# Attention scores of two units in one pass of TensorE, each in its half of the contraction rows

## The chip, the core and the metric

The kernel runs on one core of one Trainium2 chip. The metric is device time in microseconds (us): the median of several executions. Of the engines, PE is TensorE (matmuls and transposes, which write to PSUM), ACT is ScalarE, DVE is VectorE, POOL is GpSimd, and SP issues DMAs.

## What is computed

Two layers over x of 32 batch rows x 128 positions x 256 features. Each layer is a gated cross attention with 16 heads of depth 16 over a context of 128 positions (layer 1 with a key mask and a causal mask), and then a gated mixture of 8 experts with two experts for each token.

```python
x = x + tanh(g_xattn[0]) * L0_xattn(layernorm(x), ctx, ctx, ...)      # 16 heads of depth 16
x = x + tanh(g_ffn[0])   * L0_ffn(layernorm(x), ...)                  # 8 experts, top 2
x = x + tanh(g_xattn[1]) * L1_xattn(layernorm(x), ctx, ctx, mask, ...)
x = x + tanh(g_ffn[1])   * L1_ffn(layernorm(x), ...)

# attention, for each batch row b and head h:
scores = einsum('bhqd,bhkd->bhqk', q, k) / sqrt(16)
out    = einsum('bhqk,bhkd->bhqd', softmax(scores), v)
```

## The kernel before

Each engine runs a program of its own, and semaphores order them. The four stages follow each other: attention of layer 0, its experts, attention of layer 1, its experts. The change touches the attention.

**Units and steps.** A unit is four heads of one batch row: 128 queries by 4 x 128 keys, one PSUM bank of 512 columns. A batch row has 4 units, a layer has NU = 128. Four batch rows are a group, so a group is 16 steps. Every engine walks the same steps s from -8 to 147, and in each it does its share of several units that are at different stages:

- PE (`pe_attention`, line 461) in step s: transposes of the exponentials of unit s (L469), scores of unit s + 4 (through the helper `three`, L408 to L410, and in layer 1 the mask matmul L487), then whatever the step has of other work, and last the values of unit s - 2 (L552, four tiles of 128 rows by 32 columns, each a matmul that shows as two in the trace).
- ACT (`act_attention`) in step s: every fourth step the copy of the outputs OB to OS (L688); the exponentials of unit s + 2, four of 128 columns (L695); the copy of the transposed exponentials of unit s (L702); then the copies of projections, turns and logits of this step.
- DVE (`dve_attention`, line 1083) in step s: the (negated) row maximum of unit s + 3 (L1091); every fourth step the normalisation of a batch row's output (L1095, L1101); then the low parts ("rests") of what PE projected in step s - 1 (`dve_rests`: L858 turns, L864 and L866 queries, L874 and L876 keys), and then norms, statistics and the routing of tokens.

**Precision.** Operands are split in a high and a low part of type fp32r; `three` does high x high, high x low and low x high.

**The scores' operands.** QR holds the queries of a group with 8 heads x 16 features in the 128 contraction rows (m picks which 8 heads). KX holds the keys of a batch row (double buffered) block by block: for head h only rows 16h to 16h + 15 are not zero. A unit's four heads thus have keys in only half of the rows: the units with even i (z = 0) in rows 0 to 63, those with odd i (z = 1) in rows 64 to 127. The kernel before multiplies all 128 rows. The key blocks are written by 8 DMAs for each batch row (`sp_keys`, L1441), issued in step 4b - 8.

**Banks.** There are 8 PSUM banks. Scores use three in turn (SB_[i % 3]); transposes use two (PTB); values one (OB). All other work of the attention (turns x, projections q, k, v, transposes lt, logits lg, ranks rk) takes turns in one bank, BK, in layer 0, and in two, BK and BO_, in layer 1. `uses_bk` lists the uses in order of the steps, and each use waits until the one before (two before in layer 1) has been read out. In layer 0, BO_ holds the output projection (L510 transposes, then matmuls).

**Where the other work stands** (step modulo 16): keys of the next group 0 and 2, ranks 2, turns 6 and 7 (L423), queries 8 and 9, values 10 and 11, transposes for the router 13 and 14 (L525), logits 15 (L533). The output transposes (L494) are in steps 2, 6, 10 and 14. The ranks are L539 and L540. These places come from the tuples X0, Q0, K0, V0 (line 127).

Of the kernel before, what the change touches and what calls it, by code (L numbers as in the profile page):

```python
# [18 lines left out]
G = 4  # L19
# [104 lines left out]
PARTS = [Part(g, 0, G) for g in range(NG - 1)] + [Part(NG - 1, 0, G - 1), Part(NG - 1, G - 1, G)]  # L124
NU = 4 * B
FIRST, LAST = -8, 148
X0, Q0, K0, V0 = (6, 7), (8, 9), (0, 2), (10, 11)


def grp(s, k):  # L130
# [5 lines left out]
def bat(s, k):  # L136
    b, m = divmod(s - k, 4)
    return b if m == 0 and 0 <= b < B else None


def program(nc, A):
    ctx = ExitStack()
    with ctx:
        def sb(name, shape, dt=F32):
            return ctx.enter_context(nc.sbuf_tensor(name, shape, dt))

        def mark(name, keys, step=1):
            return Mark(ctx.enter_context(nc.semaphore(name)), keys, step)
# [15 lines left out]
        QR = sb("QR", [128, 2, 2, 2, 512], F32R)  # L164
# [6 lines left out]
        MK = sb("MK", [128, 2, G, 128], F32R)  # L171
        IR = sb("IR", [128, 128], F32R)
# [39 lines left out]
        KX = KXR[:, :].rearrange("p (r z m h k) -> p r z m h k", r=2, z=2, m=2, h=8)  # L212
# [25 lines left out]
        SB_, PTB, OB, BK, BO_, HBK, YB, XB = PS[0:3], PS[3:5], PS[5], PS[6], PS[7], PS[0:4], PS[4:6], PS[6:8]  # L238
# [24 lines left out]
        d_k = [mark(f"d_k{r}", [(L, b, h) for L, b in bats if b % 2 == r for h in range(8)], 16) for r in range(2)]  # L263
# [11 lines left out]
        s_th, s_bq, s_ir, s_va = (mark(n, [0]) for n in ("s_th", "s_bq", "s_ir", "s_va"))  # L275
# [7 lines left out]
        m_s, m_t, m_av = (mark(n, units) for n in ("m_s", "m_t", "m_av"))  # L283
# [4 lines left out]
        v_mx, a_p, a_pt = (mark(n, units) for n in ("v_mx", "a_p", "a_pt"))  # L288
        a_xt, v_xt, a_q, v_q, a_k, v_k, a_v = (mark(n, gt2) for n in ("a_xt", "v_xt", "a_q", "v_q", "a_k", "v_k", "a_v"))
# [5 lines left out]
        p_mf, v_mk = mark("p_mf", range(NG)), mark("v_mk", range(NG))  # L295
# [110 lines left out]
        def three(e, o, left, right, first, done):  # L406
            (wh, wl), (xh, xl) = left, right
            e.matmul(o, wh, xh, start=first, stop=False)  # L408
            e.matmul(o, wh, xl, start=False, stop=False)  # L409
            return e.matmul(o, wl, xh, start=False, stop=done)  # L410
# [15 lines left out]
        def pe_query(e, w, L, g, m):  # L426
            w.wait_ge(*s_wl[L, 0])
            w.wait_ge(*v_xt[L, g, 1])
            pe_proj(e, L, place[L, "q", g, m], 0, XT, m).then_inc(*m_q(L, g, m))

        def pe_key(e, w, L, g, m):
            w.wait_ge(*s_wl[L, 1])
            w.wait_ge(*ct_low(L, g))
            pe_proj(e, L, place[L, "k", g, m], 1, CT, m).then_inc(*m_k(L, g, m))

        def pe_value(e, w, L, g, h):
# [5 lines left out]
                                (WR[:, 2, 0, t], WR[:, 2, 1, t]), t == 0, t == 1)  # L442
            ins.then_inc(*m_v(L, g, h))

        def pe_first(e, w, L):

            if L == 0:
                w.wait_ge(*s_kz[0, 0])
                for n in range(WARM):
                    e.matmul(PTB[1][:, :], KXR[:, 0:128], KXR[:, 0:512], start=True, stop=True)  # L450
            for m in range(2):
                pe_key(e, w, L, 0, m)
            for h in range(2):
                pe_value(e, w, L, 0, h)
            for t in range(2):
                pe_turn(e, w, L, 0, t)
            for m in range(2):
                w.wait_ge(*v_k[L, 0, m])
                pe_query(e, w, L, 0, m)

        def pe_attention(e, w, L):
            pe_first(e, w, L)
            for s in range(FIRST, LAST):
                if 0 <= s < NU:
                    i, bank = s, pt_place["p", s]
                    w.wait_ge(*a_p[L, i])
                    turn_free(w, L, "p", i)
                    for h in range(4):
                        ins = e.transpose(bank[:, h * 128:(h + 1) * 128], PB[:, i % 3, h], ident)  # L469
                    ins.then_inc(*m_t(L, i))  # L470
                if 0 <= s + 4 < NU:
                    i = s + 4
                    b, m, z = i // 4, (i // 2) % 2, i % 2
                    g, j, bank = b // G, b % G, SB_[i % 3]
                    w.wait_ge(*v_q[L, g, 1])
                    if i < 2:
                        w.wait_ge(*a_v[L, 0, i])
                    w.wait_ge(*d_k[b % 2][L, b, 7])
                    if i >= 3:
                        w.wait_ge(*a_p[L, i - 3])  # L480
                    js = slice(j * 128, j * 128 + 128)
                    kh, kl = (KX[:, b % 2, p, m, 4 * z:4 * z + 4, :].rearrange("p h k -> p (h k)") for p in range(2))
                    ins = three(e, bank[:, :], (QR[:, g % 2, 0, m, js], QR[:, g % 2, 1, m, js]), (kh, kl), True, L == 0)
                    if L == 1:
                        w.wait_ge(*v_mk[g])
                        w.wait_ge(*s_ir[0])
                        ins = e.matmul(bank[:, :], IR[:, :], MK[:, g % 2, j:j + 1, :].to_broadcast([128, 4, 128]), start=False, stop=True)  # L487
                    ins.then_inc(*m_s(L, i))
                if (b := bat(s, 6)) is not None:
                    bank = pt_place["o", b]  # L490
                    w.wait_ge(*a_o[L, b])
                    turn_free(w, L, "o", b)
                    for n in range(4):
                        ins = e.transpose(bank[:, n * 128:(n + 1) * 128], OS[:, n * 128:(n + 1) * 128], ident)  # L494
# [6 lines left out]
                if L == 0 and s == 1:  # L501
                    w.wait_ge(*s_bo[0])
                    for t in range(2):
                        ins = e.matmul(BO_[:, 0:D], ON[:, 0, t * 128:(t + 1) * 128], WS[:, 3, t], start=t == 0, stop=t == 1)
                    ins.then_inc(*s_bomm(0))
                if L == 0 and (b := bat(s, 8)) is not None:
                    w.wait_ge(*v_on[0, b])
                    w.wait_ge(*(v_xup[0, b - 1] if b else s_bov[0]))
                    for t in range(2):
                        ins = e.transpose(BO_[:, t * 128:(t + 1) * 128], ON[:, b % 2, t * 128:(t + 1) * 128], ident)  # L510
                    ins.then_inc(*m_ot(b))
                if L == 0 and (b := bat(s, 10)) is not None:
                    w.wait_ge(*v_ot[b])
                    w.wait_ge(*s_wl[0, 3])
                    for t in range(2):
                        ins = three(e, BO_[:, 0:D], (OT[:, b % 2, 0, t, :], OT[:, b % 2, 1, t, :]), (WR[:, 3, 0, t], WR[:, 3, 1, t]), t == 0, t == 1)
                    ins.then_inc(*m_op(b))
                for p in PARTS:
                    k = (L,) + p.key
                    for t in range(2):  # L520
                        if s == p.lt[t]:
                            w.wait_ge(*v_xr[k])
                            bank_free(w, L, "lt", p.key, t)
                            for j in range(p.lo, p.hi):
                                ins = e.transpose(place[L, "lt", p.key, t][:, j * 128:(j + 1) * 128], xr(p.g)[:, 0, j, t * 128:(t + 1) * 128], ident)  # L525
                            ins.then_inc(*m_lt(*k, t))
                    if s == p.e1:
# [3 lines left out]
                        for j in range(p.lo, p.hi):  # L531
                            for t in range(2):
                                ins = e.matmul(place[L, "lg", p.key][:, j * E:(j + 1) * E], LT[:, t, j * 128:(j + 1) * 128], rw[:, L, t, :], start=t == 0, stop=t == 1)  # L533
# [7 lines left out]
                if 0 <= s - 2 < NU:  # L541
                    i = s - 2
                    b, m, z = i // 4, (i // 2) % 2, i % 2
                    g, j = b // G, b % G
                    v = (2 * g + j // 2) % 3
                    w.wait_ge(*a_pt[L, i])
                    w.wait_ge(*a_v[L, g, j // 2])
                    if i % 4 == 0 and b:
                        w.wait_ge(*a_o[L, b - 1])
                    for h in range(4):  # L550
                        hh = 4 * (i % 4) + h
                        ins = e.matmul(OB[32 * h:32 * h + 32, (i % 4) * 128:(i % 4) * 128 + 128], VA[:, v, j % 2, hh * 17:hh * 17 + 32],  # L552
                                       PT[:, i % 3, h], start=True, stop=True)
                    ins.then_inc(*m_av(L, i))

        def pe_turn_x(e, w, L, i):
            bank = XB[i % 2]
# [1061 lines left out]
```

## Time and profile before

| | us |
|---|---|
| median of 3 runs | 1714.6 (1713.11 to 1717.35) |
| the profiled run | 1715.98 |
| its span, first to last instruction | 1714.1 |
| attention of layer 0, its steady part | 44 to 368 |
| attention of layer 1, its steady part | 962 to 1290 |
| experts | 430 to 900, and from about 1330 on |

A row of a timeline gives start and duration in us; matmuls are pipelined, so the distance of two starts and not the duration is what a matmul costs. In square brackets stands the idle time of the engine ahead of the row and what ended it.

### The profile page before, as it was taken

How to read it: one execution, taken by the hardware profiler on the slowest of the kernel's cores; microseconds unless marked ns; L12 is line 12 of the kernel's file. 1: busy time of each engine (PE TensorE's matmuls, PEld its weight loads, DVE VectorE, ACT ScalarE, POOL GpSimd, SP SyncE). 2: the span in 40 equal slices, each digit the busy share in tenths (PEclk: the TensorE clock that was granted, in tenths of full speed). 3: DMA queues.
4: the chain of work that ended last, by engine and by line, in shares of the span. 5: the costliest groups of instructions: out<-in, count | busy, mean ns of one | idle time of the engine just before them, and what ended most of it. 6: DMA issues, size and time to landing. Idle time of an engine off the chain costs nothing.

```text
span 1714.1 us, 37051 instructions
## 1 busy us (share of the span) xinstructions
PE 1572.6 (92%) x12712; PEld 1388.5 (81%) x12712; DVE 1197.6 (70%) x2843; ACT 1233.8 (72%) x2859; POOL 827.8 (48%) x888
## 2 busy tenths in 40 slices
PE   6999999993999999999995999999994699999996
PEld 4777777772899999999994776676673699999996
DVE  4666777756587777777775778888866667666664
ACT  3887877771788888888872787777782577777774
POOL 3124443434366565655653113333323477777775
PEclk8999999995899999999997999999996799999999
DMA  3222222133877778778752223332231688887883
GB/s 108 50 51 74 72 73 75 51 87 101 252 226 232 224 232 230 224 233 229 226 178 79 72 81 102 98 102 82 80 92 60 200 231 230 225 241 218 232 235 98
DMA packets 208988, 256.56 MB, mean 150 GB/s; under 512 B 29555, under 2 KB 156788, under 8 KB 208800
## 3 DMA queue, kind: packets, MB, share of 16 engines
q1 hardware_dynamic: 186048, 218.22, 43.5%
q0 software_dynamic: 21120, 34.39, 7.7%
q8 instruction: 101, 1.65, 0.4%
q10 hardware_dynamic: 1632, 1.58, 0.3%
q14 instruction: 87, 0.71, 0.1%
HBM read 194.54 MB, written 45.74 MB: 140 GB/s over the span
## 4 chain that ended last, share of the span: by engine, by line
PE 75%; DVE 11%; POOL 4%; issue 4%; DMA 3%; ACT 2%; SPq 1%; POOLq 0%; DVEq 0%; ACTq 0%
PE ps L408 19%; PE ps L410 19%; PE ps L409 19%; PE ps L469 6%; PE ps L552 4%; POOL xs_scr L1342 2%; PE ps L563 2%; DVE mx L1091 2%; PE ps L533 1%; PE ps L494 1%; PE ps L487 1%; DVE X L1014 1%; PE ps L423 1%; SPq L1441 1%; DMA U<-xs_scr 1%
## 5 line engine op out<-in xcount | busy, mean ns | idle before, releaser
L1214 POOL TENSOR_TENSOR KXR<-U,KXR 128x1024 fp32r<-128x1024 f32 (+1 forms) x156 | 354.6, 2273 | 279.9 <-ACT KXR L747 214.5
L408 PE MATMUL ps<-QR,KXR 128*128 128x256 f32 x1248 | 362.4, 290 | 7.5 <-DVE QR L1218 7.5
L410 PE MATMUL ps<-QR,KXR 128*128 128x256 f32 x1248 | 355.9, 285 | 0.0
L409 PE MATMUL ps<-QR,KXR 128*128 128x256 f32 x1248 | 355.9, 285 | 0.0
L747 ACT ACTIVATE KXR<-U 128x1024 fp32r<-128x1024 f32 (+1 forms) x312 | 287.3, 946 | 74.8 <-PE ps L410 49.7
L695 ACT ACTIVATE U<-ps,mx 128x128 f32<-128x128 f32 x1024 | 295.6, 391 | 25.9 <-DVE mx L1091 25.6
L408 PEld LDWEIGHTS ps<-QR,KXR 128*128 128x128 f32 x1248 | 242.4, 194 | 8.8 <-DVE QR L1218 8.7
L409 PEld LDWEIGHTS ps<-QR,KXR 128*128 128x128 f32 x1248 | 242.4, 194 | 0.0
L410 PEld LDWEIGHTS ps<-QR,KXR 128*128 128x128 f32 x1248 | 242.1, 194 | 0.0
L1091 DVE TENSOR_REDUCE mx<-ps 128x4 f32<-128x512 f32 x256 | 174.8, 685 | 87.1 <-PE ps L410 38.2
L1214 DVE TENSOR_TENSOR KXR<-U,KXR 128x1024 fp32r<-128x1024 f32 (+1 forms) x156 | 174.9, 1158 | 25.2 <-ACT KXR L747 25.0
L1342 POOL DMA_INDIRECT xs_scr<-XR,PI x112 | 109.9, 981 | 142.7 <-DVE PI L1002 113.7
L469 PE MATMUL ps<-cst,U 128*128 128x128 f32 x1024 | 168.0, 287 | 2.7 <-DVE U L1101 2.2
L702 ACT ACTIVATE U<-ps 128x512 f32<-128x512 f32 x256 | 161.9, 633 | 10.6 <-PE ps L469 10.0
L773 ACT ACTIVATE U<-ps,b1s 128x256 f32<-128x256 f32 x312 | 130.4, 473 | 32.6 <-PE ps L410 32.6
L469 PEld LDWEIGHTS ps<-cst,U 128*128 128x128 f32 x1024 | 108.2, 141 | 54.1 <-issue 43.2
L1245 DVE TENSOR_TENSOR PTR<-U,PTR 128x512 fp32r<-128x512 f32 x80 | 100.6, 1293 | 64.0 <-ACT PTR L784 64.0
L408 PE MATMUL ps<-KXR,PTR 128*128 128x256 f32 x480 | 136.1, 283 | 2.4 <-ACT U L762 1.5
L1245 DVE TENSOR_TENSOR WR<-U,WR 128x512 fp32r<-128x512 f32 x76 | 97.8, 1323 | 56.7 <-ACT WR L784 56.7
L408 PE MATMUL ps<-KXR,QR 128*128 128x512 f32 x256 | 122.3, 478 | 14.9 <-ACT U L695 11.8
L409 PE MATMUL ps<-KXR,PTR 128*128 128x256 f32 x480 | 135.8, 283 | 0.0
L410 PE MATMUL ps<-KXR,PTR 128*128 128x256 f32 x480 | 135.8, 283 | 0.0
(202 smaller groups left out, 3997.0 us busy)
## 6 DMA issues: line engine op xcount, KB each, us to landing
U<-in_wpack SPq DMA_DIRECT2D x234, 512.0 KB, 4.7
U<-in_wpack SPq DMA_DIRECT2D x78, 256.0 KB, 4.1
KXR<-U SPq DMA_DIRECT2D x512, 32.0 KB
U<-xs_scr SPq DMA_DIRECT2D x39, 258.0 KB
U<-xs_scr SPq DMA_DIRECT2D x39, 257.0 KB
U<-in_ctx_t SPq DMA_DIRECT2D x16, 512.0 KB, 5.1
U<-ys_scr SPq DMA_DIRECT2D x32, 256.0 KB, 3.3
XR<-in_L_ffn_b SPq DMA_DIRECT2D x39, 128.0 KB, 3.9
```

Source lines behind the costliest of these rows:

```text
L408: e.matmul(o, wh, xh, start=first, stop=False)
L409: e.matmul(o, wh, xl, start=False, stop=False)
L410: return e.matmul(o, wl, xh, start=False, stop=done)
L469: ins = e.transpose(bank[:, h * 128:(h + 1) * 128], PB[:, i % 3, h], ident)
L695: ins = e.activation(PB[:, i % 3, h], SB_[i % 3][:, h * 128:(h + 1) * 128], ACT.Exp, bias=mx[:, i % 4, h:h + 1], scale=-1.0)
L702: e.activation(PT[:, i % 3].rearrange("p h k -> p (h k)"), pt_place["p", i][:, :], ACT.Copy).then_inc(*a_pt(L, i))
L747: e.activation(w_cols(L, WH, n), w_raw(L, n), ACT.Copy).then_inc(*a_w[n](L, i))
L773: ins = e.activation(HB[:, r, f], HBK[q][:, z * 256:z * 256 + 256], ACT.Relu, bias=b1s[:, r, f:f + 1])
L1091: e.tensor_reduce(mx[:, i % 4], SB_[i % 3][:, :].rearrange("p (h k) -> p h k", h=4), AX.X, ALU.min).then_inc(*v_mx(L, i))
L1214: e.tensor_tensor(w_cols(L, WL, n), w_raw(L, n), hi, ALU.subtract).then_inc(*l_w[n](L, i))
L1245: ins = e.tensor_tensor(low[:, 2 * q:2 * q + 2], HB[:, i % 2, 2 * q:2 * q + 2], high[:, 2 * q:2 * q + 2], ALU.subtract)
L1342: e.indirect_dma_start(xs_d[L], bass.IndirectOffsetOnAxis(ap=PI[:, g % 2, z, j:j + 1], axis=0), xr(g)[:, z, j, 0:ROWS[L]], None).then_inc( ...
```

## The change

The scores leave their place behind the transposes and move into a function of their own, `pe_scores`, which runs at the end of every even step, behind the values, and does the units s + 4 and s + 5. For each of the three products it issues two matmuls, one for each unit: contraction rows 0 to 63 into the first unit's bank, rows 64 to 127 into the second's. It waits until both banks are free, that is for the exponentials of units s + 1 and s + 2. In layer 1 two mask matmuls over all rows follow. The second key projection moves from step 2 of a group to step 1, on PE, ACT (step 1) and DVE (step 2).

```diff
-X0, Q0, K0, V0 = (6, 7), (8, 9), (0, 2), (10, 11)
+X0, Q0, K0, V0 = (6, 7), (8, 9), (0, 1), (10, 11)
...
+        def pe_scores(e, w, L, i):
+
+            b, m = i // 4, (i // 2) % 2
+            g, js, banks = b // G, slice(b % G * 128, b % G * 128 + 128), (SB_[i % 3], SB_[(i + 1) % 3])
+            w.wait_ge(*v_q[L, g, 1])
+            if i == 0:
+                for n in range(2):
+                    w.wait_ge(*a_v[L, 0, n])
+            w.wait_ge(*d_k[b % 2][L, b, 7])
+            for n in range(2):
+                if i + n >= 3:
+                    w.wait_ge(*a_p[L, i + n - 3])
+            for q, k in ((0, 0), (0, 1), (1, 0)):
+                for z, bank in enumerate(banks):
+                    hs = slice(64 * z, 64 * z + 64)
+                    ins = e.matmul(bank[:, :], QR[hs, g % 2, q, m, js], KX[hs, b % 2, k, m, 4 * z:4 * z + 4, :].rearrange("p h k -> p (h k)"),
+                                   start=(q, k) == (0, 0), stop=L == 0 and q == 1)
+                    if L == 0 and q == 1:
+                        ins.then_inc(*m_s(L, i + z))
+            if L == 1:
+                w.wait_ge(*v_mk[g])
+                w.wait_ge(*s_ir[0])
+                for z, bank in enumerate(banks):
+                    e.matmul(bank[:, :], IR[:, :], MK[:, g % 2, b % G:b % G + 1, :].to_broadcast([128, 4, 128]), start=False, stop=True).then_inc(*m_s(L, i + z))
...
-                if 0 <= s + 4 < NU:
-                    i = s + 4
...
-                    if i >= 3:
-                        w.wait_ge(*a_p[L, i - 3])
-                    js = slice(j * 128, j * 128 + 128)
-                    kh, kl = (KX[:, b % 2, p, m, 4 * z:4 * z + 4, :].rearrange("p h k -> p (h k)") for p in range(2))
-                    ins = three(e, bank[:, :], (QR[:, g % 2, 0, m, js], QR[:, g % 2, 1, m, js]), (kh, kl), True, L == 0)
...
                     ins.then_inc(*m_av(L, i))
+                if s % 2 == 0 and 0 <= s + 4 < NU:
+                    pe_scores(e, w, L, s + 4)
```

## Rows read from the trace of the kernel before

**Rows 1.** The page: busy us and share of the span; clock in 40 slices.

```profile
PE 1572.6 (92%) x12712; PEld 1388.5 (81%) x12712; DVE 1197.6 (70%) x2843; ACT 1233.8 (72%) x2859; POOL 827.8 (48%) x888
...
PEclk8999999995899999999997999999996799999999
```

**Rows 2.** Windows: stretch, length, busy us by engine, clock, DMA share, GB/s.

```profile
44.00:368.00 324.00, 319.11 (x2692) 245.02 (x2691) 223.82 (x674) 263.66 (x742) 114.36 (x250) 1.00 0.24 63
962.00:1290.00 328.00, 312.87 (x2522) 231.59 (x2520) 258.29 (x779) 245.54 (x702) 99.61 (x228) 1.00 0.33 93
...
1117.00:1140.00 23.00, 20.68 (x163) 15.24 (x160) 21.80 (x83) 16.09 (x49) 7.23 (x16) 1.00 0.13 30
1140.00:1163.50 23.50, 23.50 (x196) 17.61 (x193) 16.83 (x40) 18.11 (x51) 8.91 (x21) 1.00 0.54 164
```

**Rows 3.** Timeline, PE, layer 0: start, duration, instruction; ranks of two groups.

```profile
177.61 0.38 PE L539 MATMUL ps<-SEL,cst 128*128 128x32 f32 x2 [0.98 <-DVE U L874]
...
222.83 0.38 PE L539 MATMUL ps<-SEL,cst 128*128 128x32 f32 x2 [0.97 <-DVE U L874]
```

**Rows 4.** Timeline, PE, layer 0: values, transposes, scores of one step.

```profile
308.00 0.43 PE L552 MATMUL ps<-U,VA 128*32 128x128 f32 x8
308.35 0.66 PE L469 MATMUL ps<-cst,U 128*128 128x128 f32 x4
308.76 0.48 PE L408 MATMUL ps<-KXR,QR 128*128 128x512 f32 x1
309.08 0.40 PE L409 MATMUL ps<-KXR,QR 128*128 128x512 f32 x1
...
309.55 0.60 PE L494 MATMUL ps<-cst,OS 128*128 128x128 f32 x4
```

**Rows 5.** Timeline, PE, layer 1: mask matmul, then values.

```profile
1132.89 0.40 PE L487 MATMUL ps<-MK,IR 128*128 128x512 f32 x1
1133.22 0.43 PE L552 MATMUL ps<-U,VA 128*32 128x128 f32 x8
```

**Rows 6.** Timeline, PE, layer 0: four transposes, then values.

```profile
250.83 0.60 PE L525 MATMUL ps<-cst,XR 128*128 128x128 f32 x4
251.35 0.42 PE L552 MATMUL ps<-U,VA 128*32 128x128 f32 x8
```

**Rows 7.** Timeline, ACT, layer 0: copies of outputs, turn, queries; exponentials.

```profile
229.00 0.60 ACT L688 ACTIVATE OS<-ps 128x512 f32<-128x512 f32 x1
...
233.94 0.60 ACT L624 ACTIVATE PTR<-ps 128x512 fp32r<-128x512 f32 x1 [0.55 <-PE ps L423]
...
237.00 0.69 ACT L633 ACTIVATE QR<-ps,bqk 128x512 fp32r<-128x512 f32 x1 [0.94 <-PE ps L410]
...
237.85 1.15 ACT L695 ACTIVATE U<-ps,mx 128x128 f32<-128x128 f32 x4
```

**Rows 8.** Timeline, DVE, layer 0: maxima of units 6 and 8, reciprocal, rests.

```profile
220.72 0.68 DVE L1091 TENSOR_REDUCE mx<-ps 128x4 f32<-128x512 f32 x1
...
228.32 0.67 DVE L1091 TENSOR_REDUCE mx<-ps 128x4 f32<-128x512 f32 x1
...
231.08 0.24 DVE L1095 RECIPROCAL rec<-ps 128x16 f32<-128x16 f32 x1
...
231.76 0.69 DVE L858 TENSOR_TENSOR PTR<-ps,PTR 128x512 fp32r<-128x512 f32 x1
...
237.72 0.75 DVE L864 SCALAR_TENSOR_TENSOR QR<-ps,bqk,QR 128x512 fp32r<-128x512 f32 x1 [1.33 <-issue]
```

**Rows 9.** Timeline, layer 1: PE scores and turn, DVE maximum of unit 8.

```profile
1137.16 0.50 PE L408 MATMUL ps<-KXR,QR 128*128 128x512 f32 x1 [1.06 <-ACT U L695]
...
1138.15 0.67 DVE L1091 TENSOR_REDUCE mx<-ps 128x4 f32<-128x512 f32 x1
...
1139.61 0.63 PE L423 MATMUL ps<-cst,U 128*128 128x128 f32 x4 [0.81 <-DVE U L1035]
```

**Rows 10.** Waits of PE in 962 to 1290: total us, times, longest.

```profile
PE ps L408 <- ACT U L695: 5.3, 5, 1.1
```

More of the change, by code:

```diff
@@ L470, in pe_attention @@
                     ins.then_inc(*m_t(L, i))
-                if 0 <= s + 4 < NU:
-                    i = s + 4
[L473 to L478, printed above, removed]
-                    if i >= 3:
-                        w.wait_ge(*a_p[L, i - 3])
-                    js = slice(j * 128, j * 128 + 128)
-                    kh, kl = (KX[:, b % 2, p, m, 4 * z:4 * z + 4, :].rearrange("p h k -> p (h k)") for p in range(2))
-                    ins = three(e, bank[:, :], (QR[:, g % 2, 0, m, js], QR[:, g % 2, 1, m, js]), (kh, kl), True, L == 0)
[L484 to L488, printed above, removed]
                 if (b := bat(s, 6)) is not None:
```

## The prediction

> **What bounds the kernel now.** I read the page's busy shares first, then the windows of the two attention stages, then the timeline of one step, and last the releasers. The page has PE busy for 92% of 1714.1 us [rows 1]; the change touches only the attention of the two layers, so the windows decide. In layer 0 (44 to 368) PE is busy 319.11 of 324 us at full clock, ACT 263.66, DVE 223.82; in layer 1 (962 to 1290) PE 312.87 of 328, DVE 258.29 [rows 2]. A group of 16 steps (4 batch rows) takes 45.2 us in layer 0: the rank matmul of L539 returns from 177.61 to 222.83, each time after PE waited 1.0 us for DVE [rows 3]. In layer 1 it takes 328 / 7 = 46.9 us, and it has two halves: in 1117 to 1140 DVE is busy 21.80 of 23 us, in 1140 to 1163.5 PE is busy 23.50 of 23.50 [rows 2]. So PE is the bound in all of layer 0 and in half of layer 1.
>
> **What the change takes off PE.** A bare step has values (L552), transposes (L469), scores (three of 512 columns). Its starts are 308.00, 308.35, 308.76, 309.08 and, for what follows the third score matmul, 309.55 [rows 4]: 0.35 + 0.41 + 0.32 + 0.47. So a score slot is 0.23, and the last one is 0.33 where the column-tiled values follow a full matmul (1132.89 to 1133.22) [rows 5]. A bare step is 1.64, a pair of steps 3.28.
> After: the pair has 2 x 0.36 values and 2 x 0.52 transposes (now values follow them: 250.83 to 251.35 [rows 6]), and one score block. If the halves overlap, it is three slots: 0.32 + 0.23 + 0.33 = 0.88. Pair 2.64, gain 0.64. If they don't, it is six: 1.57, and the pair 3.33, no gain. The trace has no row-tiled matmul. Nearest row: the values' 8 matmuls of 128x32 tiles, each about 0.29 long, take 0.36 from first start to the next group's [rows 4], while 4 of the same 128 columns over the whole array take 0.41 or more. Twice the matmuls in less time, so tiles do run together; I take 0.88, and keep 1.57 for the range.
> Per group that is 8 x 0.64 = 5.1 us. Layer 1's mask matmul (L487, one for each unit) stays, 128 rows deep, and costs at most one more switch of 0.10 for each pair: gain 4.3 a group.
> Switching: the 0.33 against 0.23 above is 0.10 for a change of tile shape [rows 4, 5]. The Trainium skill (TensorEngine Tiling, Key Properties) says that a change of tiling mode drains TensorE, which speaks against this edit; the trace agrees, with 0.10 us. Going by it or by the row gives one and the same sum.
>
> **What the new order adds.** Before, the scores of unit s+4 stood in every step right behind the transposes, and gave ACT and DVE 0.8 us before PE came to the next projection. Now they stand at the end of even steps. Two things follow in layer 0, where projections, turns, logits and ranks share one bank (BK), so that each waits until the one before is read out by ACT and then DVE. First, nothing but a transpose (0.41) stands between one step's values and the next step's projection. Second, DVE's step begins with the maximum of unit s+3; for odd s these scores are now the last thing that PE issued, and DVE's rest of the previous projection is queued behind that wait. Walked through one group, with scores ready 0.06 after the next transposes start (a score matmul is 0.39 to 0.40 long, and the next group starts 0.33 after its start [rows 4, 5]), maximum 0.68, rest 0.75, DVE to PE 0.15 (estimated from the gaps of the rows):
> - step 1, key half 1 on key half 0: 0.06 + 0.68 + 0.70 + 0.15 - 0.41 = 1.2 [rows 4, 8];
> - step 9, query half 1: the same, 1.2;
> - step 7, turn 1 on turn 0: the maximum, then the output's reciprocal and scaling (231.08 to 231.76, 0.68), then the rest 0.69: 1.8 [rows 8];
> - step 8, query 0 on turn 1: copy 0.60 and rest 0.69 after the turn's 0.60, + 0.12 = 2.0, covered by 1.25: 0.75 [rows 7, 8]; before, the scores covered the rest;
> - the output transposes (steps 2, 6, 10, 14) wait for ACT's copy of OB (0.60 [rows 7]), which waits for the values just issued and for the projection's copy (0.69) of the step before: 0.7, 0.4, 0.7, 0.55;
> - the pair's second buffer: scores s+4, s+5 need the exponentials of s+2, one unit later than before. At steps 4 and 12 ACT is late with 1.15 of exponentials [rows 7]: 0.4 and 0.5.
> Sum 8.2. Gone is the wait at the rank, 1.0 [rows 3], since key half 1 is now read out one step earlier. That is what the moved projection buys; its key DMAs (SP) are issued for batch row 4g at step 16g - 8 as before, which is 6 steps after the projection, so they stay hidden, and DVE's 0.7 only moves to the step before.
> - DVE's own chain: from the maximum of unit 6 (220.72) to that of unit 8 (228.32) DVE needs 7.6 us [rows 8], less 0.66 for the moved rest and 0.4 of waiting: 6.5. It starts now only when the pair (6, 7) is through, at the transposes of step 3. The pair (10, 11) at the end of step 6 needs exponential 8: 6.5 + 0.1 + 0.68 + 1.15 + 0.1 = 8.5 us after these transposes, where PE would be there after 7.1. Add 1.4.
> Layer 0, one group: 8.2 + 1.4 - 1.0 - 5.1 = +3.5; the first and the last group have only part of this work, so 7.5 groups: +26 us. None of these waits is in the trace; they are worked out, and each could be anything from nothing (if ACT and DVE run ahead) to the value given: -5.1 to +3.5 a group.
> Layer 1 has two banks, so the waits at steps 1, 7 and 9 don't arise. In its DVE half the time is DVE's and is kept. There the pair (10, 11) must wait for exponential 8: its maximum is at 1138.15, so the scores start at 1138.15 + 0.67 + 1.15 + 0.1 = 1140.1 instead of 1137.16 [rows 9]. PE was held up to 1139.61 anyhow for the turn, and gets its transposes of step 7 about 1.1 late. In the PE half, four pairs gain 0.54 each, 2.2, and lose 0.75 (step 8), 0.7 and 0.55 (steps 10, 14) and 0.5 (step 12). Sum 1.1 + 2.5 - 2.2 = +1.4; PE's present waits there, 5 of 1.1 on ACT's exponentials [rows 10], partly hold this already, so I take +0.7 a group: 7 groups, +5. Ends: -2.2 - 0.7 = -2.9, and +1.4.
> In all +31 us on a profiled run of 1716.0 (span 1714.1 and 1.9 around it): 1747. The median of the runs is 1714.6, 1.4 lower: **1745**.
>
> **Rivals.**
> *Faster: the order's waits are small.* PE has the least slack (319 of 324), and 128 pairs x 0.64 = 82 us leave it. ACT's and DVE's busy times are 81% and 69% of layer 0 [rows 2], so they may run ahead, and the copies behind which I queue the output transposes may be gone by the time. Then only the bank hand-overs of steps 1, 7, 8, 9 stay, 4.95 - 1.0, against 5.1: -1.2 a group, -9; layer 1 at -2.9: -20. 1714.6 - 29 = 1686. It decides as soon as the added waits of a layer 0 group stay under 5.1 us. For it: 0.55 to 0.94 of ACT idle stand ahead of L624 and L633 in the rows [rows 7]. Against it: those idle times are waits for PE in the same loop, not slack.
> *The halves don't overlap.* Then 0.69 for each of 128 pairs comes on top: 31 + 88 = +119, 1834. Against it: the column-tiled values.
> *The clock falls.* PE's share in attention drops from 98% to some 87%; it now holds full clock even in 1117 to 1140, at 90% [rows 2], and the page shows 5 to 8 tenths only where PE has gaps of several us [rows 1]. Half clock in a tenth of the 650 us would cost some 30 us: 1775.
> *No change*: waits and gain even out, within 0.3%.
> The Trainium skill (TensorE: Matmul & The Clock Gate, Part 3) gives 3.07x for four row tiles; no run here shows it. By it two tiles would fall short of 2x too: at 1.54x a slot is 0.30 and not 0.23, my estimate from that page, and 3 x 0.07 x 128 = 27 us more. It lies between my forecast and the second rival.
>
> **How the numbers follow.** Forecast (1722 to 1775) 0.48; faster 0.30; no change 0.10; no or little overlap 0.08; clock 0.04. 0.3%, about 5 us, is what a measurement of this kernel can tell. Faster 0.30, same 0.10, slower 0.60. The range leaves out the worst of no overlap and the best of faster (waits near nothing in both layers, -61): 1675 to 1800.
>
> **What would show it.** Score matmuls in pairs with starts a few ns apart and 0.23 to the next pair (else the second rival); in layer 0 waits of PE ahead of L408 (queries, keys) and L423 on DVE's rests of 1 to 2 us, and ahead of L494 on ACT OS; no more wait at L539; PE busy under 290 of the layer 0 stage, and that stage at 345 to 355 us instead of 324; DVE idle before the maximum on PE. The prediction is wrong if these waits sum to under 5 us a group, or if the stage gets shorter.

## The result

The changed kernel takes 1781.1 us (median of 8, 1778.27 to 1783.65) against 1715.4 for the kernel before (8 runs in the same comparison): a ratio of 1.038, interval 1.0369 to 1.0392. It is 66 us slower. The forecast was 31 us slower.

The page of the changed kernel (busy us and share; clock in 40 slices), to be read beside [rows 1]:

```profile
PE 1565.9 (88%) x12712; PEld 1341.6 (75%) x12712; DVE 1181.3 (66%) x2843; ACT 1234.4 (69%) x2859; POOL 826.6 (46%) x888
...
PEclk7999999997699999999997998898988699999999
```

PE's busy time, in which overlapping matmuls count once, is hardly less (1565.9 against 1572.6), and the span is 64 us more. Two things work against the saving: matmuls at half clock take longer (the windows below), and PE now stops some 11 times in a group of layer 0 instead of once, where each stop lets the last matmul be seen to its end. How much either makes was not worked out. Where the 64 us arise is read from the first and last transposes of the experts (line L563 before, L572 after: count, durations, first and last start), first the kernel before, then the changed one:

```profile
L563 PE MATMUL ps<-cst,U x312: 270/272/448, 426.3 to 1680.5; 128*128 128x128 f32 x156
```

```profile
L572 PE MATMUL ps<-cst,U x312: 270/272/447, 463.3 to 1744.9; 128*128 128x128 f32 x156
```

The experts of layer 0 start 37.0 us later, the last tile of layer 1 64.4 us later: layer 0's attention costs 37 us, layer 1's 27. The experts are unchanged (from their first transposes to the first ones of layer 1's attention 515 us before, 516 after).

The timeline of PE in one stretch of layer 0, after (answers to [rows 3, 4, 6]). The six score matmuls start at 293.13, and the next transposes 0.90 later; before, two units took six slots. The rank matmul (L546, before L539) no longer waits. From transposes to values it is 0.58:

```profile
292.32 0.30 PE L546 MATMUL ps<-SEL,cst 128*128 128x32 f32 x2
...
292.77 0.42 PE L559 MATMUL ps<-U,VA 128*32 128x128 f32 x8
293.13 0.97 PE L460 MATMUL ps<-KXR,QR 64*128 64x512 f32 x6
294.03 0.66 PE L494 MATMUL ps<-cst,U 128*128 128x128 f32 x4
294.61 0.32 PE L559 MATMUL ps<-U,VA 128*32 128x128 f32 x4
```

PE's waits in the changed kernel, in 44 to 368 and then in 1000 to 1340 (total us, times, longest). Before, PE waited for two things in layer 0's 324 us, 6 us in all:

```profile
PE ps L501 <- ACT OS L697: 12.3, 25, 1.3
PE ps L423 <- DVE PTR L867: 9.9, 7, 1.4
PE ps L408 <- DVE QR L873: 6.0, 7, 0.9
PE ps L423 <- DVE U L1044: 5.8, 5, 1.2
PE ps L408 <- DVE U L883: 5.1, 6, 0.9
PE ps L494 <- DVE U L1110: 3.2, 7, 0.5
PE ps L408 <- DVE PTR L867: 2.8, 6, 0.5
PE ps L460 <- ACT U L704: 2.5, 8, 0.5
```

```profile
PE ps L408 <- DVE PTR L867: 12.3, 7, 1.8
PE ps L494 <- DVE U L1110: 10.6, 8, 1.8
PE ps L460 <- ACT U L704: 7.7, 13, 0.7
```

And the clock. The changed kernel's windows (100 to 360, 1000 to 1280, and three short ones), against full clock in all of [rows 2]:

```profile
100.00:360.00 260.00, 220.12 (x1873) 155.56 (x1873) 158.59 (x511) 182.74 (x509) 88.90 (x193) 0.97 0.22 60
1000.00:1280.00 280.00, 250.38 (x1993) 172.60 (x1992) 197.87 (x605) 196.13 (x548) 74.81 (x173) 0.93 0.30 87
251.00:255.00 4.00, 4.00 (x25) 2.86 (x25) 0.35 (x2) 2.02 (x6) 3.20 (x5) 0.57 0.54 197
1188.00:1192.00 4.00, 4.00 (x22) 2.31 (x19) 3.79 (x15) 2.40 (x7) 0.99 (x1) 0.50 0.06 14
1200.00:1203.00 3.00, 3.00 (x18) 1.59 (x16) 0.00 (x0) 1.59 (x5) 0.93 (x1) 0.51 0.67 156
```

The most useful table is by pair of steps: the distance between the starts of the transposes of unit s and unit s + 2, for s modulo 16, each a mean of groups 3 to 5 of the layer's 8 (counted from 0), worked out from the timelines. Where a stretch at half clock falls into some of the three groups and not into others, the mean mixes two values up to 3 us apart (e1, e3, e5 and e6 at steps 4 to 9, e2 at steps 0-1).

| us, steps | 0-1 | 2-3 | 4-5 | 6-7 | 8-9 | 10-11 | 12-13 | 14-15 | group |
|---|---|---|---|---|---|---|---|---|---|
| layer 0, before | 4.86 | 7.41 | 3.51 | 5.32 | 6.31 | 7.29 | 3.95 | 6.56 | 45.2 |
| changed | 6.96 | 5.37 | 3.00 | 10.74 | 7.65 | 7.33 | 3.80 | 6.56 | 51.4 |
| e1, full rows | 7.35 | 5.83 | 3.53 | 9.47 | 8.10 | 7.86 | 4.30 | 7.11 | 53.6 |
| e2, half rows, old place | 7.35 | 7.91 | 4.04 | 5.98 | 7.06 | 8.01 | 4.61 | 7.44 | 52.4 |
| e3, rests first | 5.75 | 5.37 | 2.99 | 8.36 | 6.48 | 7.33 | 3.80 | 6.56 | 46.6 |
| e5, clock held | 6.96 | 5.37 | 3.00 | 9.57 | 7.63 | 7.33 | 3.81 | 6.56 | 50.2 |
| e6, and normalisation | 5.75 | 4.84 | 3.36 | 7.36 | 6.59 | 7.34 | 3.79 | 6.56 | 45.6 |
| layer 1, before | 5.13 | 6.45 | 3.75 | 7.41 | 6.66 | 7.05 | 4.18 | 6.30 | 46.9 |
| changed | 6.08 | 6.48 | 5.86 | 5.59 | 9.52 | 7.05 | 4.31 | 6.35 | 51.2 |
| e3, rests first | 6.07 | 6.79 | 4.42 | 6.27 | 6.91 | 7.04 | 4.31 | 6.35 | 48.2 |
| e5, clock held | 6.08 | 6.48 | 4.04 | 7.91 | 7.83 | 7.04 | 4.30 | 6.35 | 50.0 |
| e6, and normalisation | 6.07 | 5.78 | 5.54 | 5.63 | 6.91 | 7.04 | 4.30 | 6.35 | 47.6 |

### The profile page after: what moved, and what is told of

Its sections match the earlier page's. It is cut to its first block, busy times and chain, and to the rows that moved or that the text cites. A ratio compares the mean times of both kernels' runs of the same rounds, so it can differ in the third digit from the quotient of the medians.

```text
span 1778.5 us, 37115 instructions
## 1 busy us (share of the span) xinstructions
PE 1565.9 (88%) x12712; PEld 1341.6 (75%) x12712; DVE 1181.3 (66%) x2843; ACT 1234.4 (69%) x2859; POOL 826.6 (46%) x888
## 4 chain that ended last, share of the span: by engine, by line
PE 68%; DVE 11%; ACT 7%; issue 6%; POOL 4%; DMA 2%; SPq 1%; POOLq 0%; DVEq 0%; ACTq 0%
PE ps L408 17%; PE ps L410 17%; PE ps L409 16%; PE ps L460 6%; PE ps L494 2%; ACT U L704 2%; DVE mx L1100 2%; PE ps L559 2%; PE ps L572 2%; PE ps L468 2%; PE ps L501 2%; POOL xs_scr L1351 2%; ACT OS L697 1%; DVE PTR L867 1%; PE ps L540 1%
## 5 line engine op out<-in xcount | busy, mean ns | idle before, releaser
L756 ACT ACTIVATE KXR<-U 128x1024 fp32r<-128x1024 f32 (+1 forms) x312 | 287.3, 946 | 74.0 <-PE ps L410 50.4
L494 PEld LDWEIGHTS ps<-cst,U 128*128 128x128 f32 x1024 | 117.1, 145 | 77.8 <-issue 44.0
L460 PE MATMUL ps<-KXR,QR 64*128 64x512 f32 x768 | 134.5, 457 | 19.5 <-ACT U L704 16.0
L1254 DVE TENSOR_TENSOR WR<-U,WR 128x512 fp32r<-128x512 f32 x76 | 98.0, 1326 | 56.9 <-ACT WR L793 56.9
```

What stands on the lines that cost most here:

```text
L460: ins = e.matmul(bank[:, :], QR[hs, g % 2, q, m, js], KX[hs, b % 2, k, m, 4 * z:4 * z + 4, :].rearrange("p h k -> p (h k)"), start=(q, k) ...
L756: e.activation(w_cols(L, WH, n), w_raw(L, n), ACT.Copy).then_inc(*a_w[n](L, i))
L1254: ins = e.tensor_tensor(low[:, 2 * q:2 * q + 2], HB[:, i % 2, 2 * q:2 * q + 2], high[:, 2 * q:2 * q + 2], ALU.subtract)
```

## The experiments

Each ratio is against the kernel before on the same chip. The experiments ran on three chips, so a difference of a few us between two of them is less sure than the ratio of either.

**e1: the new order with full rows.** Does running the halves together bring anything?

```diff
-                    hs = slice(64 * z, 64 * z + 64)
+                    hs = slice(0, 128)
```

> The changed kernel's order with the scores multiplied over all 128 contraction rows again: six matmuls one after the other for a pair instead of three slots of two. Theory (the halves overlap, and the new order is what costs): a score block of 1.57 us instead of 0.89, 0.69 more in each of 128 pairs and all of it on the path, since the block stands in every loop: 1781 + 60 to 90 = 1840 to 1870. Since PE has fewer gaps, its clock should fall less often than in the changed kernel. Rival (the halves bring nothing, the blocks are just pipelined): 1781, no change.

Measured: 1814.9 (ratio 1.058, 1.0543 to 1.0622), 34 more than the changed kernel. The halves do overlap, but less shows than expected. First, the blocks differ by less than 0.69: over full rows six score matmuls take 1.50 from first start to the next group's, against 0.90:

```profile
298.64 1.67 PE L460 MATMUL ps<-KXR,QR 128*128 128x512 f32 x6
300.14 0.60 PE L494 MATMUL ps<-cst,U 128*128 128x128 f32 x4
```

That is 0.60 a pair, 77 us and not 88. Second, the table says where the rest is: all the other pairs of layer 0 grow by 0.4 to 0.55, but steps 6 and 7 get 1.3 shorter. There the changed kernel had half clock in each of groups 2 to 6, and e1 in the last two of them only; the granted clock is 0.99 and 0.98 in the two windows, against 0.97 and 0.93. And some of the longer block falls into waits.

**e2: half rows in the old place.** Does the half row itself cost?

```diff
-                    kh, kl = (KX[:, b % 2, p, m, 4 * z:4 * z + 4, :].rearrange("p h k -> p (h k)") for p in range(2))
-                    ins = three(e, bank[:, :], (QR[:, g % 2, 0, m, js], QR[:, g % 2, 1, m, js]), (kh, kl), True, L == 0)
+                    hs = slice(64 * z, 64 * z + 64)
+                    kh, kl = (KX[hs, b % 2, p, m, 4 * z:4 * z + 4, :].rearrange("p h k -> p (h k)") for p in range(2))
+                    ins = three(e, bank[:, :], (QR[hs, g % 2, 0, m, js], QR[hs, g % 2, 1, m, js]), (kh, kl), True, L == 0)
```

> The kernel before, each unit's scores in their old place, but over 64 contraction rows only, so that no two of them run together. Theory (the order costs, not the half rows): the three matmuls take the same 0.23 us a slot, and the changes of tile shape add 0.1 us ahead of and behind each unit's scores, 0.1 to 0.2 x 256 units = 25 to 50 us: 1740 to 1765, at full clock throughout attention. Rival (half-filled rows themselves let the clock fall): granted clock under 1 in the steady part of attention, as in the changed kernel.

Measured: 1834.6 (1.070, 1.0657 to 1.0746), 119 us more than before and beyond the expected time. PE's timeline in it; then windows, the last two of them in the last group of either layer; and the last groups of the kernel before:

```profile
242.91 0.66 PE L469 MATMUL ps<-cst,U 128*128 128x128 f32 x4
243.49 0.49 PE L408 MATMUL ps<-KXR,QR 64*128 64x512 f32 x1
```

```profile
100.00:360.00 260.00, 255.28 (x1855) 173.33 (x1853) 161.99 (x505) 182.36 (x503) 84.72 (x189) 0.96 0.22 58
220.00:235.00 15.00, 15.00 (x123) 10.52 (x121) 7.92 (x23) 12.03 (x32) 3.48 (x4) 1.00 0.12 25
235.00:242.00 7.00, 7.00 (x26) 4.41 (x25) 3.13 (x13) 3.07 (x8) 0.00 (x0) 0.51 0.12 26
392.00:419.00 27.00, 27.00 (x122) 16.58 (x121) 12.09 (x46) 13.23 (x40) 7.77 (x9) 0.50 0.27 67
1358.00:1409.00 51.00, 51.00 (x218) 27.88 (x218) 21.29 (x79) 21.98 (x67) 10.59 (x22) 0.50 0.24 71
```

```profile
349.00:376.00 27.00, 25.69 (x237) 18.32 (x235) 18.00 (x64) 23.03 (x70) 11.67 (x22) 1.00 0.47 136
1261.00:1290.00 29.00, 25.73 (x224) 17.55 (x224) 20.51 (x82) 22.28 (x70) 10.36 (x20) 1.00 0.42 127
```

Two things are in it. From transposes to scores it is 0.58 and not 0.41 [rows 4], and 0.33 from the third score slot to the next full-array operation (244.06 to 244.39) instead of 0.23: a change of tile shape costs 0.17 on the one side and 0.10 on the other. A bare odd step goes from 1.64 to 1.84, and one with other work by more. And the clock falls with PE as busy as before (255 of 260), which the kernel before never did in this stretch: PE had not stopped once in the 15 us ahead of the fall at 235. That fall lies in step 0, behind the logits' matmuls of 8 columns, which are in both kernels. In the last groups, where the projections of a next group are missing, PE ran at half clock for 27 and 51 us without a stop, and those groups take 45.4 and 55.5 us up to their last transposes, against 33.8 and 33.5. The same steps hold full clock in the kernel before and, with the halves together, in the changed kernel (386 to 413 and 1326 to 1356: 1.00). So the second expectation came true: score matmuls over half the rows, alone in the array, bring low clock with no wait of PE before it. Whether the empty rows do it or the added changes of tile shape, this run doesn't say. The two terms can be told apart in size, by an estimate: added up from pairs that kept full clock, a group takes some 50.4 us in layer 0 and 50.1 in layer 1, 5.2 and 3.2 more than before. For 7.5 and 7 groups that is some 61 of the 119 us; the other half goes with the clock.

**e3: DVE's rests ahead of the maximum.** The central step of the prediction.

```diff
             for s in range(FIRST, LAST):
+                dve_rests(e, w, L, s - 1)
                 if 0 <= s + 3 < NU:
                     i = s + 3
...
-                dve_rests(e, w, L, s - 1)
```

> The changed kernel with one edit on DVE: in each step the rests of the previous step's projections come ahead of the row maximum and of the output's normalisation. Theory (PE waits because these rests are queued behind a maximum whose scores PE issues last): PE's waits on DVE's rests, about 3.7 us a group in layer 0 and 1.8 in layer 1, shrink to a third, and part of the low clock goes with them: 20 to 45 us less than the changed kernel, 1736 to 1761. Rival (the maxima come later and the exponentials with them, so the wait only moves to the scores): 1775 to 1790.

Measured: 1734.0 (1.0102, 1.0084 to 1.012), 47 us less than the changed kernel with nothing else touched, at the lower end of what was expected. In layer 0 (100 to 360) the waits on turns' rests fall from 8.5 and 1.9 us to 1.3, and those on queries' and keys' rests (4.3 and 4.2) vanish; the table shows it at steps 0-1 (-1.2), 6-7 (-2.4) and 8-9 (-1.2), and in layer 1 at 4-5 (-1.4, half of it given back at 6-7) and 8-9 (-2.6). Some 70% of the loss comes from the queue order on DVE, with the low clock that went with its gaps: PE has half clock in 2.3 us of a group in either layer now, against 3.4 and 10.2.

This run also prices the clock, since steps 6 and 7 of layer 0 fell to half clock in three of groups 2 to 6 and not in the other two. Group 3 and group 4:

```profile
182.27:191.18 8.91, 6.76 (x53) 4.65 (x49) 6.14 (x19) 5.55 (x17) 6.02 (x7) 0.81 0.43 134
229.44:236.87 7.43, 5.28 (x52) 3.65 (x48) 6.08 (x19) 5.52 (x17) 4.84 (x6) 1.00 0.44 139
```

One such stretch costs 1.5 us of time. In e1 the same two steps take 8.98 or 10.46, also 1.5 apart.

**e5: the clock held.** Matmuls into a bank that is free at that point, with no reader:

```diff
+        def pe_hold(e, bank, n):
+            for _ in range(n):
+                e.matmul(bank[:, :], IR[:, :], WR[:, 0, 0, :, :].rearrange("p t n -> p (t n)"), start=True, stop=True)
...
+                    if L == 1 and (g := grp(s, 4)) is not None:
+                        bank_free(w, L, "xt", g, 0)
+                        w.wait_ge(*s_ir[0])
+                        pe_hold(e, place[L, "xt", g, 0], 7)
...
+                    if L == 0 and grp(s, 6) is not None:
+                        turn_free(w, L, "o", b)
+                        pe_hold(e, bank, 5)
...
+                            if L == 1 and name == "q" and n == 0:
+                                turn_free(w, L, "p", s + 1)
+                                pe_hold(e, pt_place["p", s + 1], 6)
...
+                            if L == 0 and name == "xt" and n == 0:
+                                pe_hold(e, place[L, "xt", g, 0], 4)
```

> The changed kernel with matmuls that compute nothing used (their bank is overwritten later) placed where PE waits before its clock falls: in layer 1 seven ahead of the transposes of step 4 and six ahead of the first query projection, in layer 0 five ahead of the output transposes of step 6 and four ahead of the first turn, for each group. Theory (the clock is a term of its own: about 3.4 us a group at half clock in layer 0 and 10 in layer 1): granted clock 1.00 through both attentions, and 20 to 35 us less than the changed kernel, 1746 to 1761. Rival (only the waits cost; at half clock PE would have waited anyway): 1781 or a few us more for the added matmuls.

Measured: 1776.2 (1.0348, 1.0331 to 1.0365), 5 us less than the changed kernel, neither theory's number. In groups 2 to 6 the clock did hold but for one stretch in layer 0 and three in layer 1. The window of layer 1 (0.93 in the changed kernel):

```profile
1000.00:1280.00 280.00, 259.34 (x2100) 179.25 (x2099) 202.09 (x630) 196.70 (x553) 76.06 (x179) 0.99 0.30 87
```

By the table it gives 1.2 at steps 6-7 of layer 0 and 1.7 at steps 8-9 of layer 1, and 1.8 at steps 4-5 of layer 1, but the last is given back at steps 6-7 (+2.3): there the turn waits for DVE's norm, which is no earlier. So the low clock is a term, and the smaller one: 1.5 us for a stretch where nothing else binds (e3), which for one such stretch in each of five groups of either layer makes some 15 us, an estimate. The 5 us that came back are less, because the added matmuls also stand where the clock had not fallen: at steps 6-7 of groups 0 and 1 of layer 0 they cost 1.7 each (6.17 and 6.88 in the changed kernel, 7.82 and 8.53 here).

**e4: the key projection moved, alone.**

```diff
-X0, Q0, K0, V0 = (6, 7), (8, 9), (0, 2), (10, 11)
+X0, Q0, K0, V0 = (6, 7), (8, 9), (0, 1), (10, 11)
```

> The kernel before with the second half of the change alone: K0 = (0, 1). Theory: the rank's wait on DVE (1.0 us a group in layer 0) goes, and a wait of the second key half on the first one's rest comes in its place, covered but for some 0.1 by values, transposes and scores; nothing in layer 1: 5 us faster to no change, 1709 to 1716. Rival (the moved projection itself costs part of what the whole change costs): over 1722.

Measured: 1708.0 (0.9962, 0.9948 to 0.9977). This part of the change is by itself a gain of 7 us, and faster than both kernels. A group of layer 0 takes 44.0 us and not 45.2, one of layer 1 46.9 as before. Its windows:

```profile
100.00:360.00 260.00, 260.00 (x2219) 201.54 (x2218) 184.99 (x588) 215.69 (x604) 102.72 (x220) 1.00 0.25 67
```

PE is busy in all of 260 us. The other half was not tried without this one: with the key projection in step 2 and the scores at the end of the step, PE's rank in step 2 waits for DVE's rest, DVE's rest in step 3 stands behind the maximum of unit 6, and the scores of unit 6 stand behind the rank. That circle is read from the waits in the code, no run shows it; it would never end. So the move isn't only the small gain that the prediction saw in it, it is what makes the new place possible.

**e6: the output normalisation ahead of the maximum as well.** The edit against e3; the block leaves its place behind the maximum:

```diff
                 dve_rests(e, w, L, s - 1)
+                if (b := bat(s, 7)) is not None:
+                    w.wait_ge(*m_o[L, b])
...
                 if 0 <= s + 3 < NU:
                     i = s + 3
```

> The changed kernel with DVE's step in the order rests, output normalisation, maximum. In e3_rests_first 2.2 us a group in layer 1 remain in which the transposes of step 4 wait for the normalisation, which waits for the maximum of unit 6 and that for its scores. Theory: this wait goes, 0.5 us of the like in layer 0, and the outputs are free earlier: 8 to 16 us less than e3_rests_first, 1718 to 1726. Rival (the later maximum delays exponentials and the next pair by as much): 1732 to 1736.

Measured: 1726.7 (1.0071, 1.0043 to 1.0099), 7 less than e3, just short of the expected 8 to 16, and the intervals of the two ratios overlap. The waits of PE in 1000 to 1280, first e3, then e6:

```profile
PE ps L494 <- DVE U L1111: 11.2, 6, 2.2
...
PE ps L460 <- ACT U L704: 4.2, 9, 0.5
```

```profile
PE ps L460 <- ACT U L704: 10.5, 12, 1.4
PE ps L494 <- DVE U L1105: 6.1, 6, 1.2
```

The wait of the transposes on the normalisation halves, and the scores now wait for exponentials instead. In this half of layer 1's group DVE is the busiest engine (21.32 of 23 us in 1127 to 1150, PE 20.24), so what is put first there mostly decides who waits.

**e7: the output transposes behind the projections.** PE's block of L501 moved behind the loop over projections, on top of e6.

```diff
+                for name, at, project in (("xt", X0, pe_turn), ("q", Q0, pe_query), ("k", K0, pe_key), ("v", V0, pe_value)):
...
                 if (b := bat(s, 6)) is not None:
                     bank = pt_place["o", b]
...
-                for name, at, project in (("xt", X0, pe_turn), ("q", Q0, pe_query), ("k", K0, pe_key), ("v", V0, pe_value)):
```

> e6_norm_before_max, and on PE the output transposes come behind the projections of the same step instead of ahead of them, so that ACT's copy of the outputs is covered. Theory: PE's waits on ACT's copy, 1.9 us a group in layer 0 and 1.2 in layer 1, mostly go in the two of four steps that have a projection (2 and 10): 8 to 15 us less than e6_norm_before_max, about 1710. Rival (the copies of the projections then come late on DVE and the wait returns one step on): as e6_norm_before_max.

Measured: 1736.0 (1.0113, 1.0096 to 1.013), 9 more than e6. The expectation was wrong. The waits on ACT's copy fall from 8.0 to 3.3 us in layer 0 (100 to 360), but the turn of step 6 now stands in front of the output transposes and waits for its norm with nothing under it (5.7 to 11.5 us), and the clock falls at that step in all of groups 2 to 6 instead of in one of them: steps 6 to 7 go from 7.36 to 8.80. By e3's 1.5 for a stretch, the clock is most of that difference.

**e8: the control, DVE's new order in the kernel before.** The same two blocks moved as in e6.

> The control: the kernel before with e6's order on DVE (rests, normalisation, maximum) and nothing else. Theory (the maximum was no obstacle while the scores stood early in the step): no gain, 1710 to 1720. Rival (DVE's order was bad for either kernel, and the gain of e3 and e6 has nothing to do with where the scores stand): 20 us or more faster, under 1695.

Measured: 1719.3 (1.0019, 1.0005 to 1.0032). No gain, slightly worse. So e3's 47 us are not a flaw of the old order; they are what that order costs once the scores stand last in PE's step. (The control has e6's order on DVE; e3's alone was not run in the kernel before.)

**e9: the pair behind the transposes of odd steps.** On top of e6:

```diff
                     ins.then_inc(*m_t(L, i))
+                if s % 2 and 0 <= s + 3 < NU:
+                    pe_scores(e, w, L, s + 3)
...
-                if s % 2 == 0 and 0 <= s + 4 < NU:
-                    pe_scores(e, w, L, s + 4)
```

> e6_norm_before_max with the pair in another place: in odd steps, right behind the transposes, units s + 3 and s + 4, which need the exponentials of s and s + 1 and not of s + 1 and s + 2. Theory (the place decides: here the block stands between one step's values and the next projection, and the exponentials have a step more): the waits of the scores on exponentials go (10.5 us in 280 of layer 1), 10 to 25 us less than e6: 1702 to 1717. Rival (the waits come from reading out a single bank and from ACT's copies, wherever the pair stands): 1722 to 1732.

Measured: 1753.7 (1.0222, 1.0202 to 1.0242), 27 more than e6, against both expectations. The wait for exponentials in layer 1 falls as expected (3.9 us). Other waits are longer (those on ACT's copy of the outputs in layer 0 come to 13.7 us in 100 to 360, against 8.0), but in sum the waits hardly change: 22 us against e6's 20 in layer 0 (100 to 360), 26 against 28 in layer 1 (1000 to 1280). A group takes 48.1 and 49.7 us, 2.5 and 2.1 more than e6's, and that is PE's busy time: 44.0 and 45.0 us a group against 41.9 and 42.7. The granted clock is 0.96 and 0.97 in the two windows, against 0.99 and 0.98; from the half-clock time in groups 3 to 5 (3.6 and 4.6 us a group, e6 1.1 and 2.3) some 1.2 us a group is the clock's, an estimate. The rest fits the changes of tile shape, since a full-array operation now follows the transposes less often, but no run shows that part by itself.

**e10: e6 with full rows.**

> e6_norm_before_max with full rows, six slots instead of three, as e1_full_rows was to the changed kernel. It says what running the halves together is worth once DVE's order no longer waits on them. Theory: with fewer waits more of the 0.69 x 128 = 88 us shows than the 34 of e1 against the changed kernel: 45 to 80 more than e6's 1727, 1772 to 1807. Rival (the pairs are off the path in most steps in either order): 1755 to 1765.

Measured: 1769.6 (1.0319, 1.0301 to 1.0336), 43 more than e6: just under the expected 45 to 80. Running the halves together brings 34 us in the new order and 43 with DVE's order mended, about half of the 77 us by which PE's own work differs (0.60 for each of 128 pairs, e1).

## Why the prediction was wrong in size

**The gain was nearly right.** Score pair 0.88 forecast, 0.90 measured (293.13 to 294.03). The nearest row, the column-tiled values, told rightly that row tiles run together, and the estimate of 0.30 for a slot did not come true: three of them would make the block 1.09. The second rival fell: the same block over full rows takes 1.50, and e1 is 34 us slower than the changed kernel. Transposes to values were 0.52 in the forecast and 0.58 measured: the row that I took has a full-array matmul ahead of its transposes, here a tiled one stands there. So a bare pair is 2.78 and not 2.64, and the gain 0.50 and not 0.64 for each, 1.1 us less for a group.

**The direction was right, and for the stated reason.** e3 took DVE's queue order away, 47 us went; e8 showed that it is the pairing of this order with the new place. The rival on the other side (ACT and DVE run ahead, 1686) fell with it: PE's waits in layer 0 came to 7.7 us a group, not under 5.1. One sign did not come: PE busy under 290 us in layer 0's stage, which was to take 345 to 355. The stage took 361 and PE was busy in 309:

```profile
44.00:405.00 361.00, 309.48 (x2686) 217.10 (x2685) 217.00 (x669) 262.26 (x741) 111.95 (x248) 0.98 0.22 58
```

**Layer 0, by pairs of steps.** What the prediction's terms give for each pair, against the table:

| | 0 to 3 | 4-5 | 6-7 | 8-9 | 10-11 | 12-13 | 14-15 | sum |
|---|---|---|---|---|---|---|---|---|
| forecast | -0.4 | -0.2 | +3.0 | +1.3 | +0.1 | -0.1 | -0.1 | +3.5 |
| measured | +0.1 | -0.5 | +5.4 | +1.3 | 0.0 | -0.2 | 0.0 | +6.2 |

(Steps 0 to 3 stand together because the moved key projection takes its own time from the second pair to the first.) Six of the seven columns agree within 0.5, though some of them by luck, since the gain in each was 0.14 too large and some waits were too: at steps 4 and 5 no wait of 0.4 on exponentials came. The step that failed is 6 to 7, 2.4 too small, which is most of why layer 0 lost 37 us and not 26. Two terms of the sum failed there: the clock, which stood at nothing, and DVE's chain from the maximum of unit 6 on, which was put at the wrong place. ACT's timeline, then PE's waits behind it (step 6, then step 7):

```profile
246.88 1.14 ACT L704 ACTIVATE U<-ps,mx 128x128 f32<-128x128 f32 x4 [1.15 <-DVE mx L1100]
247.89 0.61 ACT L711 ACTIVATE U<-ps 128x512 f32<-128x512 f32 x1
248.37 0.63 ACT L697 ACTIVATE OS<-ps 128x512 f32<-128x512 f32 x1
```

```profile
250.86 0.84 PE L423 MATMUL ps<-cst,U 128*128 128x128 f32 x4 [1.16 <-DVE U L1044]
...
256.93 0.65 PE L423 MATMUL ps<-cst,U 128*128 128x128 f32 x4 [1.42 <-DVE PTR L867]
```

The late maximum delays the exponentials of unit 7, and ACT's copy of the outputs is queued behind them (PE's output transposes wait 1.3 us, not 0.4); then the turn waits 1.16 for DVE's norm, which I had left out; and after these two gaps PE runs at half clock up to 254.5 (0.57 in 251 to 255), which costs 1.2 by e5 and 1.5 by e3 and stood in no sum. Instead I had the chain act only at the score pair at the step's end, at 1.4, where PE did not wait at all. The wait of step 7 was there, at 1.4 and not 1.8. Added up, PE waited 1.3 + 1.2 + 1.4 = 3.8 us in this pair, and the working had 0.4 + 1.8 + 1.4 = 3.6: the sum of the waits came out by luck, and the largest part of the 2.4 that are missing is the clock's 1.5.

**Layer 1.** Forecast +0.7 a group, measured +4.3. I had halved the sum from 1.4 to 0.7, on the ground that PE's present waits hold part of it; they don't, and that choice was wrong. The first eight steps gave +1.3, for which the working had 1.1, but that is luck: the working's wait at the pair (10, 11) did not come, and the +1.3 is +1.0 at steps 0-1 and +2.1 at steps 4-5 (the transposes of step 4 wait up to 1.8 for the normalisation, and half clock follows) less 1.8 at steps 6-7. The other failed step is 8 to 9: +2.9 measured, +0.2 forecast. DVE's timeline there, and PE behind it:

```profile
1195.42 0.69 DVE L1100 TENSOR_REDUCE mx<-ps 128x4 f32<-128x512 f32 x1 [1.73 <-PE ps L468]
1196.03 0.25 DVE L1104 RECIPROCAL rec<-ps 128x16 f32<-128x16 f32 x1
1196.31 0.42 DVE L1110 TENSOR_TENSOR U<-ps,rec 128x256 f32<-128x256 f32 x1
1196.77 0.48 DVE L1114 SCALAR_TENSOR_TENSOR X<-U,th,X 128x256 f32<-128x256 f32 x1
1197.17 0.68 DVE L867 TENSOR_TENSOR PTR<-ps,PTR 128x512 fp32r<-128x512 f32 x1
1197.77 0.68 DVE L1100 TENSOR_REDUCE mx<-ps 128x4 f32<-128x512 f32 x1
1198.37 0.68 DVE L867 TENSOR_TENSOR PTR<-ps,PTR 128x512 fp32r<-128x512 f32 x1
```

```profile
1199.20 0.47 PE L408 MATMUL ps<-PTR,WR 128*128 128x512 f32 x1 [1.75 <-DVE PTR L867]
```

I had counted that two banks free the turns of each other, which is true (steps 6 to 7 are 1.8 shorter), and priced the query's wait by the copy and the rest of its own turn. But DVE idles 1.73 us for the maximum of unit 10, and only then come the seven operations shown, of which the query needs the last. The wait that the second bank took from step 7 comes back at step 8, where the query needs the data and not the bank: 1.75 us, priced at 0.75. It also brings 3 us at half clock, priced at nothing; e5 gets 1.7 of it back, e3 2.6 of both.

**The clock** was a rival with a chance of 0.04 and should have been a term of the sum: in groups 2 to 6, one stretch of some 3 us at 1.2 GHz a group in layer 0, and in layer 1 one of some 7 and one of some 3, each right behind PE gaps of 0.7 to 1.8 us. The working had the low clock only behind gaps of several us, read from the profile's 40 slices. Its cost is the smaller part of the 66 us, some 15 us by e3's price, of which 5 came back net in e5. But it is more than a third of the 35 us by which the forecast was short. That the rival's time, 1775, lies near the measured 1781 is luck: it had 30 us for the clock, and too little for the rest.

**The key projection** was priced at -1.0 of waiting for a group of layer 0; alone it gave -1.2 there and nothing in layer 1 (e4).

## What to carry to other kernels

An engine's queue is part of a matmul's place: before moving a block to the end of a step, list for every engine the first instruction of its step that needs the block, and everything queued behind it, for here the order of one queue was worth 47 us. Carry a late result through every queue to every reader, also those that have nothing to do with it (ACT's copy of the outputs behind the exponentials), and price it where it first bites. And try the parts alone: the part of this change that looked like housekeeping was the only one that made the kernel faster than before.

## What the hardware showed

Two row tiles of 64 by 128, each 512 columns, into two banks: six matmuls in 0.90 us from first start to the next group's, where the same six over full rows take 1.50 (e1). A change from transposes of the whole array to a 64-row tile costs 0.17 us (0.58 against 0.41 in e2), and to 32-column tiles as much (0.58 from 294.03 to 294.61 in the changed kernel); behind a matmul of 512 columns it is 0.10, from the whole array to column tiles [rows 4, 5] as from 64 rows back to the whole array (0.33 from 244.06 to 244.39 in e2). So here the price went with what ran ahead of the change and not with the kind of tile. The Trainium skill (TensorEngine Tiling, Key Properties) says that a change of tiling mode drains TensorE; the traces agree, with these figures.

The share of busy time of PE didn't foretell the clock. In e2 the granted clock fell at 235 behind 15 us without a stop, and stood at 0.50 for 27 and 51 us of the last groups with PE busy in all of them; with full rows, or with the two halves together, the same groups held 1.00. And in the changed kernel PE had stopped for 1.3 and 1.2 us ahead of a fall (251 to 255 at 0.57).
